# Placing of SBUF buffers at 512-byte multiples, with set distances between matmul partners

### What does this kernel compute?

```python
q = (x @ Wq).reshape(B, nb, WIN, HK, nrep, HD)      # k and v likewise, with HK heads
scores = jnp.einsum('bnqhrd,bnkhd->bnhrqk', q, kcat) * scale
attn = jax.nn.softmax(jnp.where(allowed, scores, NEG), axis=-1)
out = jnp.einsum('bnhrqk,bnkhd->bnqhrd', attn, vcat)
x = _layernorm(x + out.reshape(B, T, H * HD) @ Wo)
...
base_up = xt @ w_up.T
base_gate = xt @ w_gate.T
for e in range(NUM_EXPERTS):
    c = jnp.sum(jnp.where(sf == e, wf, 0.0), axis=1)
    lo_up = LORA_ALPHA * (xt @ up_A[e].T @ up_B[e].T)
    lo_gate = LORA_ALPHA * (xt @ gate_A[e].T @ gate_B[e].T)
    h_e = jax.nn.silu(base_up + lo_up) * (base_gate + lo_gate)
    ch = c[:, None] * h_e
    mixed_h = mixed_h + ch
    lora_down = lora_down + LORA_ALPHA * (ch @ down_A[e].T @ down_B[e].T)
out = mixed_h @ w_down.T + lora_down
x = _layernorm(x + out)
```

### What was edited?

The order of the buffers changes so that the large ones begin at multiples of 512 bytes: the small ones are gathered in front, with a filler `lead` of 192 bytes, or behind the large ones. A helper `apart` puts a filler in front of a buffer and another behind it, so that the buffer alone is shifted within a line of 512 bytes. By it `attn_xt` lies 128 bytes past a multiple, `attn_v_sb` 320, `attn_q_sb` 384, `attn_o_sb` 256, `down` within `split_area` 96 and `ffn_y_parts` 352; their partners lie at multiples. `attn_xt` moves into the place of `x1t_in`, whose first load therefore waits for the last query projection; `ffn_y_masked` moves into the raw weights' buffer. No arithmetic and no order of instructions on an engine changes.

```diff
+LEAD = 48
+LINE = 512
+APART_X, APART_V, APART_Q, APART_O, APART_DOWN, APART_Y = 128, 320, 384, 256, 96, 352
...
+def apart(place, name, shape, dt, shift):
+
+    if shift:
+        place(name + "_before", [P, shift // 4])
+    buffer = place(name, shape, dt)
+    if shift:
+        place(name + "_behind", [P, (LINE - shift) // 4])
+    return buffer
...
+    at[0] += APART_DOWN // 4
     w.down = parts(HC, D)
+    at[0] += (LINE - APART_DOWN) // 4
...
-        gate_sb = local("gate_sb", [P, DC, E])
...
-        xt = local("xt", [P, 2, DC, GT], F32R)
+        xt = keep.x1t_in[:, :, :].bitcast(F32R).rearrange("p a (c n) -> p a c n", c=DC)
         kt = local("kt", [P, KV, WIN + GT])
-        v_sb = local("v_sb", [P, GW, 2, KV * HD], F32R)
-        q_sb = local("q_sb", [P, GW, REP, WIN])
+        v_sb = apart(local, "v_sb", [P, GW, 2, KV * HD], F32R, APART_V)
+        q_sb = apart(local, "q_sb", [P, GW, REP, WIN], F32, APART_Q)
...
-        o_sb = local("o_sb", [P, 2, 2, TT, REP, P], F32R)
+        o_sb = apart(local, "o_sb", [P, 2, 2, TT, REP, P], F32R, APART_O)
...
                 sp_.wait_ge(keep.x1t_stored, 16 * (NG - 1))
+                sp_.wait_ge(q_done, 8 * NG)
                 sp_.dma_start(keep.x1t_in[:, :, :], x1t_dram.rearrange("(c p) (n t) -> n p c t", p=P, t=GT2)[0])\
...
-        [product_z, c_rows, gated, mixed_sb] = carve(raw, [(4, GT2), (4, GT2), (2, GT2), (1, GT2)])
+        [product_z, c_rows, gated, mixed_sb, _, y_masked] = carve(raw, [(4, GT2), (4, GT2), (2, GT2), (1, GT2), (1, P), (2, GT2)])
...
-        y_masked = local("y_masked", [P, 2, GT2])
-        y_parts = local("y_parts", [P, 2, GT2], F32R)
+        y_parts = apart(local, "y_parts", [P, 2, GT2], F32R, APART_Y)
...
-        keep.ident, keep.ident_bf, keep.ones = sbuf("ident", [P, P]), sbuf("ident_bf", [P, P], BF16), sbuf("ones", [P, P])
-        keep.minus_half = sbuf("minus_half", [P, TT2])
-        keep.x1_cur = sbuf("x1_cur", [P, TT, D])
-        keep.x1t_cur = sbuf("x1t_cur", [P, DC, GT])
-        keep.x1t_in = sbuf("x1t_in", [P, DC, GT2])
-        keep.turned = sbuf("turned", [P, 2, DC * GT2], F32R)
-
         keep.logits, keep.same = sbuf("logits", [P, NT * E]), sbuf("same", [P, NT, E])
...
+        keep.ident_bf, keep.minus_half = sbuf("ident_bf", [P, P], BF16), sbuf("minus_half", [P, TT2])
+        sbuf("lead", [P, LEAD])
+        keep.ident, keep.ones = sbuf("ident", [P, P]), sbuf("ones", [P, P])
+        keep.x1_cur = sbuf("x1_cur", [P, TT, D])
+        keep.x1t_cur = sbuf("x1t_cur", [P, DC, GT])
+        keep.turned = sbuf("turned", [P, 2, DC * GT2], F32R)
...
+        keep.x1t_in = apart(sbuf, "x1t_in", [P, DC, GT2], F32, APART_X)
```

More of the change, by code:

```diff
@@ L220, in attention_phase @@
         x1t_first = keep.turned[:, :, :].rearrange("p a (c n) -> p a c n", c=DC)
-        o_sb = local("o_sb", [P, 2, 2, TT, REP, P], F32R)
+        o_sb = apart(local, "o_sb", [P, 2, 2, TT, REP, P], F32R, APART_O)
         summed = local("summed", [P, TT, D])
-        stats = local("stats", [P, TT, 6])
-        mean_var = local("mean_var", [P, TT, 2])
-        var_eps = local("var_eps", [P, TT])
         minus_half = keep.minus_half
-        rstd = local("rstd", [P, TT])
         x1_cur = keep.x1_cur
@@ L232, in attention_phase @@
         mask_table = local("mask_table", [P, NG, WIN])
+        neg_max = local("neg_max", [P, 2 * GW])
+        row_sum = local("row_sum", [P, 2 * GW])
+        spare = local("spare", [P, 2 * KV + 1])
+        row_inv = local("row_inv", [P, 2 * GW])
+        stats = local("stats", [P, TT, 6])
+        mean_var = local("mean_var", [P, TT, 2])
+        var_eps = local("var_eps", [P, TT])
+        rstd = local("rstd", [P, TT])
+        gate_sb = local("gate_sb", [P, DC, E])
         logits, order = keep.logits, keep.order
@@ L948, in expert_phase @@
         parts = local("parts", [P, 2, 3, 2, GT2], F32R)
-        y_masked = local("y_masked", [P, 2, GT2])
-        y_parts = local("y_parts", [P, 2, GT2], F32R)
+        y_parts = apart(local, "y_parts", [P, 2, GT2], F32R, APART_Y)
         summed = local("summed", [P, TT2, D])
+        mask_wide = local("mask_wide", [P, 2, TT2, ER], BF16)
+        c_wide = local("c_wide", [P, 2, TT2, P])
         stats = local("stats", [P, TT2, 6])
@@ L956, in expert_phase @@
         spare = local("spare", [P, 1])
-        mask_wide = local("mask_wide", [P, 2, TT2, ER], BF16)
-        c_wide = local("c_wide", [P, 2, TT2, P])
         tile_max = local("tile_max", [P, 2 * B])
```

### Where does the old version spend its time?

The page is one execution under the profiler, slowest core; times in us unless marked ns, Lnnn a source line. Parts: engine busy times, 40 slices in busy tenths (PEclk is TensorE's granted clock), DMA queues, the critical chain, the costliest instruction groups (busy, mean ns, idle before and its releaser), DMA issues. The chain is left out here.

```text
span 1218.9 us, 24616 instructions
## 1 busy us (share of the span) xinstructions
PE 1177.7 (97%) x8389; PEld 1093.6 (90%) x8389; DVE 893.3 (73%) x2638; ACT 665.4 (55%) x1857; POOL 86.2 (7%) x111
## 2 busy tenths in 40 slices
PE   6999999999999999999999998899999999999995
PEld 6999999999999999999999997788888888888874
DVE  5686676676676676676676887678878787888877
ACT  5765665665665665665665665444444444444432
POOL 3000000000000000000000000110120111010000
PEclk9999999999999999999999999799999999999998
DMA  5131101101101101101101002000101001010001
GB/s 170 39 124 36 34 0 34 34 0 34 34 0 34 34 0 34 34 0 34 34 0 35 26 10 87 1 18 18 35 18 36 28 26 50 17 35 18 18 18 35
DMA packets 35259, 38.89 MB, mean 32 GB/s; under 512 B 2064, under 2 KB 30864, under 8 KB 35216
## 3 DMA queue, kind: packets, MB, share of 16 engines
q1 hardware_dynamic: 35216, 38.35, 9.7%
HBM read 25.76 MB, written 12.58 MB: 31 GB/s over the span
## 5 line engine op out<-in xcount | busy, mean ns | idle before, releaser
L601 ACT ACTIVATE attn_prob<-attn_neg_s,attn_neg_max 128x128 f32<-128x128 f32 x512 | 198.7, 390 | 117.7 <-DVE attn_neg_max L746 117.7
L83 PE MATMUL bank<-attn_xt,split_area 128*128 128x256 f32 x1920 | 245.4, 283 | 9.4 <-DVE split_area L722 7.8
L83 PEld LDWEIGHTS bank<-attn_xt,split_area 128*128 128x128 f32 x1920 | 232.5, 190 | 9.9 <-issue 9.7
L83 PE MATMUL bank<-attn_wo_sb,attn_o_sb 128*128 128x256 f32 x1536 | 192.7, 281 | 0.0
L83 PEld LDWEIGHTS bank<-attn_wo_sb,attn_o_sb 128*128 128x128 f32 x1536 | 184.2, 188 | 0.1
L1326 ACT ACTIVATE ffn_parts<-raw 128x512 fp32r<-128x512 f32 (+1 forms) x144 | 91.1, 633 | 165.1 <-DVE raw L1412 160.5
L722 DVE TENSOR_TENSOR turned<-bank,turned 128x512 fp32r<-128x512 f32 x128 | 82.5, 686 | 99.2 <-ACT turned L587 99.1
L587 ACT ACTIVATE turned<-bank 128x512 fp32r<-128x512 f32 x128 | 69.8, 595 | 131.2 <-PE bank L478 131.0
L467 PE MATMUL bank<-attn_kt,attn_q_sb 128*128 128x128 f32 x1024 | 126.6, 277 | 0.7 <-ACT attn_q_sb L609 0.7
L467 PEld LDWEIGHTS bank<-attn_kt,attn_q_sb 128*128 128x128 f32 x1024 | 120.9, 194 | 1.0 <-ACT attn_q_sb L609 0.9
L1374 DVE TENSOR_TENSOR ffn_parts<-raw,ffn_parts 128x512 fp32r<-128x512 f32 (+1 forms) x144 | 100.4, 698 | 20.8 <-ACT ffn_parts L1326 19.2
(11 more groups left out here) (157 smaller groups left out, 1791.4 us busy)
## 6 DMA issues: line engine op xcount, KB each, us to landing
attn_xt_raw<-x_t SPq DMA_DIRECT2D x16, 256.0 KB, 2.8
attn_x_res<-x SPq DMA_DIRECT2D x16, 256.0 KB, 2.9
x_dram<-x_cur SPq DMA_DIRECT2D x16, 256.0 KB, 3.0
x1t_dram<-x1t_cur SPq DMA_DIRECT2D x16, 256.0 KB, 2.1
x1t_in<-x1t_dram SPq DMA_DIRECT2D x8, 512.0 KB, 3.8
ffn_x_res<-x_dram SPq DMA_DIRECT2D x8, 512.0 KB, 3.9
out<-ffn_summed SPq DMA_DIRECT2D x7, 512.0 KB, 3.2
raw<-wq SPq DMA_DIRECT2D x4, 512.0 KB, 8.9
```

Of the source, the lines that this page charges most:

```text
L83: last = eng.matmul(out, stationary(a, c), moving(b, c), start=start and m == 0, stop=stop and m == n - 1, skip_group_check=True)
L601: last = act.activation(out, src, ACT.Exp, bias=neg_max[:, n:n + 1], scale=-1.0, accum_out=row_sum[:, n:n + 1])
```

### What were the times without the change?

| what | value |
|---|---|
| time, median of 3 runs | 1219.99 us (1219.77 to 1220.61) |
| profiled execution: its own time, span of its profile | 1220.71 us, 1218.9 us |
| TensorE (PE) busy | 1177.7 us, 97% |
| VectorE (DVE) busy | 893.3 us, 73% |
| ScalarE (ACT) busy | 665.4 us, 55% |
| mean granted TensorE clock | 0.988 |
| 256-column matmuls, `attn_xt` by `split_area` | 1920 |
| 256-column matmuls, `attn_wo_sb` by `attn_o_sb` | 1536 |
| 256-column matmuls, `turned` by `attn_v_sb` | 768 |
| 256-column matmuls, `split_area` by `ffn_parts` and by `ffn_y_parts` | 640 |
| 512-column matmuls, `turned` by `split_area` | 312 |
| 512-column matmuls, `ffn_x1t` by `split_area` | 312 |

### What did the forecast say?

TensorE was taken to bound both halves, busy 97% of the span; 9.6 us on attn_xt, 8.8 us on other 256-column products and 2.5 us on 512-column ones made 21 us, so 1199 us, range 1176 to 1219 us.

### Faster or slower?

The edit hardly moved the run time (+0.29%).

The changed kernel takes 1224.32 us (median of 8 runs, 1222.83 to 1226.74), against 1220.67 us for the kernel before in the same runs. The ratio is 1.0029, with a 95% interval of 1.0019 to 1.0039: slower by 2.3 to 4.8 us. The executions differ a little in the granted TensorE clock, and the time with it, but the order stays: at a mean of 0.99 the kernel before took 1219.31 us (one execution, of a later session) and the changed one 1222.83 to 1223.5 us (three).

The account below looks back on a forecast made before the run.

Parts of the forecast that it names:

- the term for the 256-column products: All 4864 256-column matmuls: new distances return 5 ns each on attn_xt (9.6 us) and 3 ns on the rest (8.8 us).
- the 512-column term: 512-column products from turned: same offset as split_area instead of 96 bytes off gives 312 matmuls 8 ns each, 2.5 us.
- a rival: 256-column products: a distance costs 8 ns on half of 4864, 19 us more, 1239 us; chance of slower 0.13.
- The other side it named: The slower case for 256-column products: 8 ns on half of 4864, 19 us more; chance of slower by over 0.2% 0.13.
- the shared place: First expert load waits for the last query projection, which ends before the stored tile awaited anyway: costs nothing.

### Why was the prediction wrong?

**The main cause.** The change makes the kernel 0.29% slower because it moves two large products to slower distances. The 1536 matmuls of the output projection (`attn_wo_sb` by `attn_o_sb`) go from 32 bytes between the starts of moving and stationary operand to 0 (288 and 256 in the layout, but the pace repeats every 256 bytes): 119.9 ns against 117.9 with the products run alone, 3.1 us for all of them, and 4.0 us of busy time in the kernel. The 1920 of x (`attn_xt` by `split_area`) go from 64 to 128 bytes: 118.6 against 117.9 ns alone, 1.3 us, and 3.2 us in the kernel, where between 80 and 600 us 12 of 57 runs of x went at 113.5 ns before and none after (as an estimate 1920 x 12/57 x 4.4 ns = 1.8 us more). With the output projection's distance alone put back the kernel took 1217.93 us, ratio 0.9983 (0.9974 to 0.9991) to the kernel before; the output projection got its 4.0 us back, and the head output (`turned` by `attn_v_sb`), which was not touched, won 1.4 us. With that of x alone put back it took 1221.24 us, ratio 1.0005 (0.9993 to 1.0017). With the distances of before for all 256-column products, on the aligned buffers, it took 1213.93 us, ratio 0.995 (0.9938 to 0.9963): those distances are the loss, and the rest of the change is a gain.

**The step that failed: the size and sign of the term for the 256-column products.** The prediction took 107 ns as their floor, saw 11 to 14 ns of loss, and expected a third back, 5 ns on x and 3 ns on the rest, 18 us in all. Both ends of that were misread. The 107 ns came from another product, 16 score records of 128 columns in 1.71 us; in the trace those start 112 ns apart, 15 times, and the next run starts 31 ns after the last. The 121 ns of x held one gap of some 200 ns at the start of each run; the rest stood at 118, and some runs at 113.5. The lowest steady pace in any run was 113.3 ns, so there were 4 to 5 ns to win, not 11 to 14. And the change did not pick distances that win them: x went up by 3.2 us and the output projection by 4.0 us of busy time, the head output stayed at 100.8 us.

The prediction had one priced row that spoke about direction, a 512-column product that lost 8 ns at 96 bytes, and used it for the 512-column term and for a rival. For 256 columns it had no row that compared two distances, and it assumed that set distances are good distances. The sum should have stood near zero with both signs open.

**The other side it named was the right one, too large.** It said that a distance could cost the 256-column products 8 ns on half of them, 19 us. It cost 2.0 ns on the output projection and 0.7 ns on x with the products alone, some 4 us; with the lost runs of x at 113.5 ns the two groups were busy for 7.2 us more.

**Right: the 512-column term.** Predicted 2.5 us from moving `turned` from 96 bytes to 0. At full clock these matmuls went from 233.9 to 227.4 ns from start to start, 2.0 us for all 312. The group's busy time fell by more, from 84.7 to 81.3 us, and the expert half took 3.7 us less; part of both is the clock, whose granted mean between 750 and 785 us was 0.76 before and 0.80 after.

**Right: the shared place costs nothing.** The prediction took the first expert load's wait for the last query projection as free. With the shared places alone, all distances as before, the kernel took 1220.55 us, ratio 1.0003 (0.9992 to 1.0014).

**What the distance does.** The starts of successive matmuls fall into a repeating pattern of gaps: a steady 120 at 0 bytes, 117, 122, 120, 119, 115 at 128 bytes, a steady 113 to 114 at best. At 64 and 192 bytes two patterns exist, of 118 and of 113.5 ns, and the matmuls ahead choose: with all 256-column products at 64 no run of x, head output or output projection between 80 and 600 us went at 113.5 ns and the kernel took 1219.19 us, while with the operands of x at the same places within a line the distances of before on the aligned buffers gave 34 of 58 runs of x at 113.5 ns. That the read of the weights and that of the moving operand meet is argued from this and from the shift of the costly distances with 64 stationary columns; where they meet was not shown. The Trainium skill, page TensorE: Matmul & The Clock Gate, section Step-by-step: what each phase is for, says that loading the next weights takes no read bandwidth from the running matmul, as TensorE has two read ports. The runs speak against it for these products, without showing which read waits: the pace went from 113.3 to 120 ns with the distance of the two operands alone. The same page, section Back-to-back issue gap, gives columns / 2.4 + 2.5 ns for the gap of an isolated matmul; the 128-column bf16 mask products of this kernel agree, at a median of 56 ns from start to start. The 256-column fp32r products do not: their lowest is 113.3 ns, where an estimate by that formula is 109.2 ns.

**The version that beats both.** With the moving operand 112 bytes past the stationary one for x, head output, output projection and down (`split_area` by `ffn_parts`), and their stationary ones at multiples of 512, the kernel took 1205.97 us, ratio 0.9878 (0.9861 to 0.9896). With the same distance made by moving the stationary operands of head output and output projection to 400 bytes it took 1220.95 us.

Still open: why 112 bytes enters the pattern of 113 ns from every side, and why at that distance a stationary operand at an odd multiple of 16 bytes (and so a moving one at an even multiple) keeps it out, while at 64 bytes starts of 16 and 400 let one entry in four run at 113.3 ns.

### What carries over to other kernels?

Where matmuls stand back to back, the byte distance between moving and stationary operand is worth a sweep of the products alone, in steps of 16, with several things ahead and from the start places of the kernel, before any distance goes into a kernel: here it separated 1226 us (all distances 0) from 1206 us. Read the pace from start to start of single matmuls, without the first gap of a run; a run's length divided by its count misled by 3 to 5 ns. A round address is no goal in itself: all operands at 512-byte multiples was the slowest layout of those measured. And compare stretches at the same granted clock: here 1.5 of the 3.4 us that one group of products won lay where the clock differed.

### What was not expected of the hardware?

- The pace of fp32r products repeats every 256 bytes of distance: 119.9 ns at 0 and at 256, 117.9 at 32 and 288.
- The best distance depends on the columns: 0 is, with 96, the slowest for 256 columns (119.9 ns) and the fastest for 512 (227.7 to 228.7 ns, against 233 to 234 at most others).
- One distance can hold two paces, 113.3 and 117.8 ns at 64 bytes, and a run keeps the one it entered for its 24 matmuls.
- The lowest paces are 113.3 ns for 256 columns and 227 for 512, in proportion to the columns.
- The place counts in steps of 16 bytes: at a distance of 112, stationary starts of 0 and 32 gave 113.3 to 115.3 ns, a start of 400 gave 119.9 to 120.1. At a distance of 64, starts of 16 and 400 gave 113.3 and 118.4 ns, much as 0 did.
